# Moving the third block's u split, one load of x rows and three sums in PSUM in an eight-core adaptive FFN kernel

**Trace summary.** How to read it: one execution, slowest core, us unless ns; L and a number is a source line. 1 busy time by engine, 2 the same in 40 slices (tenths; PEclk the granted TensorE clock), 3 DMA queues, 4 the chain that set the end, 5 groups by cost and what they waited for, 6 DMA issues and landing times.

```text
span 233.5 us, 2815 instructions; the slowest of 8 cores (226.3 to 233.5 us)
## 1 busy us (share of the span) xinstructions
PE 216.5 (93%) x1079; PEld 188.0 (81%) x1079; DVE 170.8 (73%) x209; ACT 92.1 (39%) x138; POOL 18.9 (8%) x20
## 2 busy tenths in 40 slices
PE   8999999999999899999992399989959999999993
PEld 6999999988888689999981388867848888888882
DVE  4389969569999999749751999479999990545113
ACT  4367579687014104702510835454451001551001
POOL 0100005000000600030000000000001515000000
PEclk9999999999999999999999589999988999999999
DMA  5899989970399496797699924999760000042002
GB/s 127 254 310 306 322 260 274 254 250 22 65 348 245 114 280 207 144 239 193 170 238 300 302 85 102 292 342 301 268 183 1 0 0 0 4 134 90 34 11 90
DMA packets 24910, 41.80 MB, mean 179 GB/s; under 512 B 2882, under 2 KB 13250, under 8 KB 24642
## 3 DMA queue, kind: packets, MB, share of 16 engines
q1 hardware_dynamic: 23170, 39.54, 57.6%
q10 hardware_dynamic: 1728, 2.10, 3.1%
HBM read 37.44 MB, written 4.19 MB: 178 GB/s over the span
## 4 chain that ended last, share of the span: by engine, by line
PE 74%; DMA 11%; DVE 9%; issue 3%; SPq 1%; ACT 0%; DVEq 0%; ACTq 0%
PE ps L1170 23%; PE ps L1171 22%; PE ps L1172 22%; DMA w_raw<-in_w_tiles 8%; DMA xe_raw<-in_x_t 4%; PE ps L1184 3%; PE ps L1197 2%; PE ps L1252 2%; DVE w_lo L730 2%; DVE acc L800 1%; DVE acc_pair L800 1%; DVE ps L892 1%; DVE xe_raw L823 1%; DVE w_raw L790 1%; DVE w_raw L784 1%
## 5 line engine op out<-in xcount | busy, mean ns | idle before, releaser
L1170 PE MATMUL ps<-w_hi,x_hi 128*128 128x512 f32 (+2 forms) x278 | 100.2, 360 | 3.0 <-DVE ps L892 2.4
L1171 PE MATMUL ps<-w_lo,x_hi 128*128 128x512 f32 (+2 forms) x278 | 99.4, 358 | 0.0
L1172 PE MATMUL ps<-w_hi,x_lo 128*128 128x512 f32 (+2 forms) x278 | 99.3, 357 | 0.0
L1170 PEld LDWEIGHTS ps<-w_hi,x_hi 128*128 128x128 f32 x278 | 52.8, 190 | 10.3 <-DVE ps L892 2.8
L555 ACT ACTIVATE w_hi<-w_raw 128x1024 fp32r<-128x1024 f32 (+2 forms) x40 | 37.5, 960 | 58.2 <-DMA w_raw<-in_w_tiles 32.5
L1172 PEld LDWEIGHTS ps<-w_hi,x_lo 128*128 128x128 f32 x278 | 52.8, 190 | 6.6
L1171 PEld LDWEIGHTS ps<-w_lo,x_hi 128*128 128x128 f32 x278 | 52.9, 190 | 6.3
L730 DVE TENSOR_TENSOR w_lo<-w_raw,w_hi 128x1024 fp32r<-128x1024 f32 (+2 forms) x40 | 43.7, 1100 | 1.5 <-ACT w_hi L555 1.5
L549 POOL PARTITION_ALL_REDUCE wsum_bc<-wsum x5 | 17.7, 3550 | 166.7 <-DVE wsum L805 86.5
L555 ACT ACTIVATE u_hi<-ps 128x512 fp32r<-128x512 f32 (+2 forms) x12 | 8.9, 772 | 42.0 <-PE ps L1172 42.0
L730 DVE TENSOR_TENSOR u_lo<-ps,u_hi 128x512 fp32r<-128x512 f32 (+2 forms) x12 | 10.6, 912 | 16.1 <-ACT u_hi L555 16.1
(11 more groups left out here) (124 smaller groups left out, 206.4 us busy)
## 6 DMA issues: line engine op xcount, KB each, us to landing
w_raw<-in_w_tiles SPq DMA_DIRECT2D x29, 512.0 KB, 8.3
x_raw<-in_x_t SPq DMA_DIRECT2D x6, 512.0 KB, 11.0
res<-in_x_rows SPq DMA_DIRECT2D x3, 1024.0 KB, 10.2
x_raw<-in_x_t SPq DMA_DIRECT2D x8, 256.0 KB, 7.2
out<-res SPq DMA_DIRECT2D x8, 256.0 KB, 2.3
w_first<-in_w_tiles SPq DMA_DIRECT2D x7, 256.0 KB, 6.1
w_raw<-in_w_tiles SPq DMA_DIRECT2D x7, 256.0 KB, 6.0
res<-in_w_tiles SPq DMA_DIRECT2D x8, 196.0 KB, 7.1
```

The costliest lines, as they stand in the source:

```text
L1170: mm(dst, a_hi, m_hi, start=start, stop=False, skip_group_check=onto)
L1171: mm(dst, a_hi, m_lo, start=False, stop=False, skip_group_check=onto)
L1172: return mm(dst, a_lo, m_hi, start=False, stop=stop, skip_group_check=onto)
```

**Starting point.**

| | us |
|---|---|
| median of the 3 runs shown | 245.63 |
| lowest and highest of them | 234.22, 245.69 |
| the profiled execution | 235.3 |
| its span on the slowest core (core 1), first to last instruction | 233.5 |
| spans of the eight cores | 226.3 to 233.5 |
| TensorE busy (share of the span) | 216.5 (93%) |
| VectorE | 170.8 (73%) |
| ScalarE | 92.1 (39%) |
| GpSimd | 18.9 (8%) |
| read from HBM, written | 37.44 MB, 4.19 MB |

**Task.**

```python
att = softmax(mlp(cond_128))                               # 32 x 8
agg_w = einsum('bk,koi->boi', att, weight[..., 0])         # a 128 x 128 matrix per batch
agg_b = att @ bias_k
h0 = einsum('boi,bih->boh', agg_w, x) + agg_b[:, :, None]  # 32 x 128 x 2048
base_out = einsum('bsd,od->bso', h0, W_base) + b_base      # 2048 -> 2048
weights = sparsemax(einsum('bsd,ed->bse', h0, W_router) + b_router)
h = einsum('bsd,edr->bser', h0, lora_A)
expert_out = einsum('bser,bse,ero->bso', h, weights, lora_B)
return x + base_out + expert_out
```

**Patch.** Nothing is added to or taken from the computation; instructions and loads change places, and waits are counted anew.

1. On ScalarE, the copies of u and the seeds of block 2 stand ahead of the copy of SIX,1. On VectorE, u's split and a(1)'s split stand ahead of SIX,1's sum. The copies of THREE and the `keep` copies are ordered anew behind them.
2. On SP, the x quarter of a(2) and SEVEN's first staged rows are issued behind THREE's pairs, where they stood behind SIX,0. The 1 MB of x rows of block 3 is issued behind TWO,1, where it stood behind SIX,0. SEVEN's second staged rows are issued behind a(3)'s x quarter, where they stood ahead of FOUR's pairs. The last block's x rows wait for SEVEN,1's sum (they overwrite its staging place) and no longer for a(2).
3. FOUR's two pairs are split ahead of SEVEN,1, which waits for the staged rows, on ScalarE and VectorE. `late_splits` maps a pair to the count that fits the new order.
4. On VectorE, `join_two` stands ahead of SEVEN,1's sum, `join_lower` ahead of a(3)'s split, and `join_upper` ahead of the second WHOLE pair's column sum and split; ScalarE's copy for `join_right` stands ahead of that pair's copy too.

```diff
+SPLIT_ORDER = [FIRST + p * HP + j for p, j in ((SEVEN, 1), (FOUR, 0), (FOUR, 1))]
+SPLIT_PLACE = dict(zip(SPLIT_ORDER[1:] + SPLIT_ORDER[:1], SPLIT_ORDER))
-RES_AFTER = [14, 15, 22, 28, 39]
+RES_AFTER = [14, 15, 22, 37, 39]
+        def late_splits(i):
+            return splits(unit(2 * SPLIT_PLACE.get(i, i)))
...
                 if n == LAST:
-                    sp.wait_ge(a_added, 3)
+                    sp.wait_ge(sum_made, made_by(of_product(SEVEN, 1)))
...
-                if i == of_product(SIX, 0):
+                if i == of_product(THREE, 1):
                     load_three_x()
                     load_seven(0)
                 if i == of_product(SEVEN, 1):
                     load_a(2, x_quarter(0, 1))
-                    load_seven(1)
                 if i == of_product(FOUR, 1):
                     load_a(3, x_quarter(1, 0))
+                    load_seven(1)
...
-            hi_late(of_product(SIX, 1))
             hi_u(PLAIN - 1, 0)
             hi_u(PLAIN - 1, 2)
             for b in range(BATCH):
                 seed(PLAIN - 1, b)
+            hi_late(of_product(SIX, 1))
+            keep(0, SET[LAST], 0, ONE)
             hi_late(of_product(THREE, 0))
-            hi_late(of_product(THREE, 1))
-            keep(0, SET[LAST], 0, ONE)
             store(PLAIN - 1, 0)
             store(PLAIN - 1, 1)
+            hi_late(of_product(THREE, 1))
+            keep(1, SET[LAST], 1, FIVE)
             hi_a(2)
             hi_late(of_product(SEVEN, 0))
-            keep(1, SET[LAST], 1, FIVE)
-            hi_late(of_product(SEVEN, 1))
             store(PLAIN - 1, 2)
             store(PLAIN - 1, 3)
             hi_late(of_product(FOUR, 0))
             hi_late(of_product(FOUR, 1))
+            hi_late(of_product(SEVEN, 1))
...
-            hi_late(WHOLE + 1)
             act.wait_ge(joined, 3)
             copy(kept(0), quad(SET[LAST - 1], 1)).then_inc(q_copied, 1)
-            for i in range(WHOLE + 2, NP):
+            for i in range(WHOLE + 1, NP):
                 hi_late(i)
...
-                dve.wait_ge(w_hi_done, splits(unit(2 * i)))
+                dve.wait_ge(w_hi_done, late_splits(i))
...
+            lo_u(PLAIN - 1, 0)
+            lo_u(PLAIN - 1, 2)
+            lo_a(1)
             add_before(of_product(SIX, 1))
             lo_late(of_product(FIVE, 1))
-            lo_u(PLAIN - 1, 0)
-            lo_u(PLAIN - 1, 2)
             add_before(of_product(THREE, 0))
+            finish(PLAIN - 1, 0)
             lo_late(of_product(SIX, 0))
-            lo_a(1)
+            finish(PLAIN - 1, 1)
             add_before(of_product(THREE, 1))
             lo_late(of_product(SIX, 1))
-            finish(PLAIN - 1, 0)
-            finish(PLAIN - 1, 1)
             lo_late(of_product(THREE, 0))
+            lo_late(of_product(THREE, 1))
             make_a(2)
             add_staged(of_product(SEVEN, 0), 4)
-            lo_late(of_product(THREE, 1))
-            lo_a(2)
             finish(PLAIN - 1, 2)
             finish(PLAIN - 1, 3)
+            lo_a(2)
             lo_late(of_product(SEVEN, 0))
+            lo_late(of_product(FOUR, 0))
+            lo_late(of_product(FOUR, 1))
+            join_two()
             add_staged(of_product(SEVEN, 1), 5)
-            join_two()
             make_a(3)
             lo_late(of_product(SEVEN, 1))
-            lo_late(of_product(FOUR, 0))
-            lo_late(of_product(FOUR, 1))
+            join_lower()
             lo_a(3)
-            join_lower()
...
             join_right()
+            join_upper()
             sum_whole(WHOLE + 1)
-            join_upper()
             sum_whole(WHOLE + 2)
...
-                    pe.wait_ge(w_split, splits(unit(2 * i)))
+                    pe.wait_ge(w_split, late_splits(i))
```

2 lines of the change are left out of this document (1 added, 1 removed).

**After the run.** Run time went down by 3.9%.

| | kernel before | changed kernel |
|---|---|---|
| median of 4 executions, us | 239.93 | 225.84 |
| all four, us | 245.69, 234.22, 245.63, 234.02 | 224.9, 225.86, 238.55, 225.81 |
| profiled execution / span of its slowest core, us | 235.3 / 233.5 | 224.9 / 223.0 |
| spans of its eight cores, us | 226.3 to 233.5 | 217.8 to 223.0 |

The changed kernel takes 0.9605 of the time before (95% interval 0.9518 to 0.9692): 4% faster. The ratio leaves out the long executions (245.6, 238.55); in that of 238.55 two cores had a mean granted clock of 0.87, where all eight had 0.98 or more in the other three.

The account below looks back on a forecast made before the run. TensorE was taken as the bound, with time to win only at two pauses. Savings 8.0 + 1.9 + 0.6 + 2.4 + 1.5 = 14.4, less 1.1, bring span 233.5 to 220.2; plus 1.8 around it, 222 us; range 218 to 233.

Parts of the forecast that it names:

- The case read on a longer execution, 232: Whole kernel: the same expected gain, but measured on an execution of the longer sort, reading 232 us; chance 0.13.
- The walks of both engines: Step-by-step timing of VectorE and TensorE from about 120 us, ending with TensorE finishing TWO at 160.6 us.
- 1.1 for SEVEN,1: SEVEN's second half: TensorE wants its split at 145.8, gets it at 146.9; this 1.1 us pause is deducted from the gain.
- the x quarter, SEVEN's staged rows, both SEVEN pairs and the next x quarter, 1.9 each: 133.5: Load queue behind THREE's pairs: 1.9 us per load at 276 GB/s, so the next x quarter lands at 133.5 us.
- The u split moves ahead: ONE's end: u's copies and splits ahead of SIX,1's sum remove the 8.0 us pause and 1.9 us of clock loss.
- the first edit: Block 2's u copies, seeds and splits go ahead of SIX,1's copy and sum; credited with 8.0 and 1.9 us.
- Third edit: Before the last block: PSUM joins ahead of column sums save a 2.4 us pause and 1.5 us of clock.
- (b): Rival: SIX,1's load still lands at 127.8, so TensorE pauses at FIVE's and SEVEN's second halves; 226 us, chance 0.09.
- (c): Rival: SEVEN,1's staged rows land late at 147.7, its split 5.5 us later; 227.5 us, chance 0.03.
- (d): Rival: SEVEN,1's staged rows land near 160, holding TWO's pairs and later loads on SP; about 241 us, chance 0.04.
- (a): Rival: denser TensorE work lowers the granted clock, so the new kernel alone pays 10.3 us; 232 us, chance 0.05.
- the rule of the Trainium skill: Clock: a current limiter takes a die to 1.95 GHz when three or more of its cores run dense matmuls.

Follow-up runs that it names:

- rows_back: Changed kernel with only the 1 MB of x rows issued behind SIX,0 again; median span 218.7 us.
- u_only: Kernel before with only block 2's u copies, seeds and splits moved ahead of SIX,1's copy and sum; median span 226.7 us against 229.5.
- loads_only: Kernel before with only the loads moved as in the change, all ScalarE and VectorE orders old; median span 223.4 us against 229.5.
- u_back: Changed kernel with SIX,1's copy and sum ahead of block 2's u work again; median span 220.1 us against 219.1 on the same chip.
- join_back: Changed kernel with the upper join behind the second WHOLE pair's column sum and split again; median span 220.2 us.
- splits_back: Changed kernel with FOUR's two copies and splits behind SEVEN,1's again; median span 219.4 us.

**Why the prediction was right, and where it was not.**

**Direction and size.** 13.3 us were forecast off the span and 10.5 came (233.5 to 223.0), 224.9 against 222.0; the range held it. The case read on a longer execution, 232, was too low: that execution took 238.55. The walks of both engines were close: TensorE wanted SEVEN's second half at 145.6 (forecast 145.8); outputs 0 did not wait, nor did FIVE or TWO; SIX,1 landed at 117.5 (forecast 118).

**The term that was mis-sized: "1.1 for SEVEN,1".** The step was "the x quarter, SEVEN's staged rows, both SEVEN pairs and the next x quarter, 1.9 each: 133.5". On the slowest core it landed at 136.0. From there to the end of SEVEN,1's split VectorE took 13.4 us (136.05 to 149.41), as forecast (133.5 to 146.9); so the longer pause is all in the landing. Over the eight cores it landed at 132.3 to 136.0, 133.6 in the middle: the forecast met the middle core, and the slowest sets the time. The reckoning put every 0.52 MB at 276 GB/s from 118 on. Between 118 and 124 the loads moved 203 GB/s: 6 x 73 GB/s is 0.44 MB short, or 1.6 of the 2.5 us. That pairs are issued one by one as steps free their buffers, so that too little is in flight until the staged rows are issued, fits the room that rows_back found. The pause was 3.87, 2.8 over the forecast, and brought a clock loss of 1.5 us that I had not counted behind a pause of 1.1. That makes 4.3, and the span missed by 2.8 only. Most of the other 1.5 lies in the sum itself, which does not agree with its own walk: the walk brings the last block from 173.66 to 160.6, 13.1 earlier, and with the 1.5 of clock behind it 14.6 come off, a span of 218.9, where the sum took off 13.3. The last block started at 164.8, 4.2 behind the walk. The sum left out a wait of 0.44 us ahead of FOUR in the trace before, and small steps between the products.

**The step that named the wrong cause: "The u split moves ahead... Saved: 8.0 and... the 1.9".** The pause needed two things at once, the late load and u behind it. Either edit removes it: u_only has no wait for u, loads_only none either, and u_back, with the loads early, costs at most 1 us. On the kernel before, the first edit alone is worth 2.8 us (229.5 to 226.7) and the loads 6.1 (229.5 to 223.4). I priced the first as if the second were there, and gave the second only what was left. So the time came out near the forecast because both edits were made together; the split of the gain between them was wrong.

**Third edit: "Saved: the 2.4 of the pause and the 1.5 of the clock".** Shown in part. In the slowest core of the changed kernel the upper join was ready at 161.9 and TensorE came at 164.8; with the old order, 2.3 later, it would still have been in time. The forecast that the old order would cost 1.2 holds in the three early cores of join_back (0.84 to 0.86, with the clock at 1.00 behind it), not in the slowest. Yet loads_only, which has the old order of joins and of splits, pays 2.4 there on all four cores, and splits_back, with the old splits and the new joins, pays nothing there on its four: from SEVEN,1's sum to the end of the upper join VectorE takes 19.5 us (core 3) where loads_only takes 22.9 (core 4). So with the old splits the joins' order makes the upper join 3.4 us earlier, more than the 2.4; part of that is paid elsewhere, as TensorE waits 1.57 ahead of FOUR in two of the four cores. With the new splits the order is worth 0.9 or nothing.

**What the forecast did not see:** SP standing 15.3 us behind SEVEN,1's staged rows. I treated those rows' move only as something that could go wrong. It brings the last x quarter from 152.96 to 140.84. That this, rather than SIX,1's earlier place, gives the loads a large part of their 6 us is an inference from the traces, u_only's above all, where the late quarter carries the pause; no run moved the one without the other.

**The rivals and the signs.** (b) did not come: SIX,1 landed in 5.1 us. (c), staged rows late, did not come in the slowest core: they landed at 143.4, and VectorE's sum on them started at 144.66 without a gap. In core 3 it came in small, 1.67 us. The pause at SEVEN that I had kept as the sign of (c) was mostly the quarter's, so that sign was badly chosen: VectorE's gaps, ahead of the quarter's sum and ahead of SEVEN,1's, tell the two apart, not TensorE's pause. (d) did not come: SP's last hold was 5.6 us. (a), the clock: in the profiled execution it was 1.00 in the stages without a pause, as forecast. Of the signs, four held (no wait for u, none for the upper join, the clock at 1.00 from 124 to 142, SIX,1's sum at 121.27 without a wait for its load) and three did not: VectorE has a gap of 4.95 us, the last block starts at 164.8 and not near 161, and TensorE's row falls at a new place by 3.87 us. By its own last sentence, "over 3 us", the prediction was wrong there. The sentence that the trace, with all eight cores dense, does not agree with the rule of the Trainium skill is true of that trace, but too narrow a ground, as the next section but one shows.

**What to carry to other kernels.**

When an instruction waits for a load and others queue behind it, ask first why the load is late: read the DMA-issuing engine's own waits, since one descriptor that waits for a buffer holds every load behind it (15.3 us here), and price each edit both alone and with the others in place, because two edits can each remove the same pause. Before moving a load to make room, look at the GB/s of the stage it leaves: here a megabyte fitted at no visible cost into stages of 218 and 236 GB/s that then carried 274 and 325. Behind a change that moves a pause, place the new pause by timing its input on every core of one execution: here it followed the landing on seven of eight, and the eighth showed a second input. Compare the follow-up kernel with its base on the same chip, since the base's own longest pause was 3.87 us in one profiled execution and 1.58 in another.
